# One chunk's input loaded as two halves through two DMA queues, with the parameters queued behind one half

## The chip, the cores and the metric

The kernel runs as the same program on 8 cores of one Trainium2 chip, in two dies of four. The batch of 16 sequences is divided, two to a core; no core needs anything from another. The metric is the device time of the slowest core, in microseconds (us).

## What is computed

A sequence has 256 positions of 128 channels. Each goes through one Mamba block with a small feed-forward part, and then through the sum of eight gated expert feed-forwards; there are layer norms between them. Cut to its core:

```python
def mamba(x):                                   # x: [L=256, 128]
    xi, z = split(x @ in_proj_w.T)              # 256 channels each
    xc = silu(causal_conv4(xi) + conv_b)
    dt, B, C = split(xc @ x_proj_w.T)           # ranks 8, 16, 16
    dt = softplus(dt @ dt_proj_w.T + dt_proj_b)
    h_t = exp(dt_t * A) * h_{t-1} + dt_t * B_t * xc_t       # 16 states
    y = (h . C) + D * xc
    return (y * silu(z)) @ out_proj_w.T

x = x + mamba(layernorm(x) * g1 + b1)
x = x + relu((layernorm(x) * g2 + b2) @ ffn_w1.T + ffn_b1) @ ffn_w2.T + ffn_b2
x = layernorm(x0 + x)                           # x0: what came in
x = layernorm(x + sum_e (silu(x @ Wg[e]) * (x @ Wu[e])) @ Wd[e])     # 8 experts
```

## The kernel before, in words

The two sequences of a core are its chunks, c = 0 and c = 1. A chunk of x lies in SBUF as `xf[:, c, j, :]`: 128 partitions hold positions, and j = 0, 1 is the lower and upper half of the 256 positions. The program of each engine is written out by hand and ordered by semaphores; from the scans on, tables (`PE_AT`, `DVE_AT`, `ACT_AT`, `POOL_AT`, `SP_AT`) interleave chunk 1's Mamba work with chunk 0's. The change is ahead of all tables, in the first ten microseconds of chunk 0:

- SyncE (SP) issues the loads: x of chunk 0 (L310, 128 KB), the input projection `win_sb` (L312, 256 KB), x of chunk 1 (L310), `xproj_sb`, `dtw` and the first expert weights. They follow one another on SP's DMA queue (q1 of the profile's page).
- ScalarE (ACT) issues two loads on its own DMA queue (q10): `par` (L746, 128x54, 27 KB), in which all small parameters are packed, and `b2_rows` (L747, 64 KB; the trace calls it `b_rows<-ffn_b`), which is first read near 48 us. Then it loads a table (L748), waits for `par`, takes the exponential of A_log (L751), loads another table (L752), negates (L754), and builds four diagonal matrices of convolution taps (`make_taps(1)`, L645). Only then comes `evac1(0)` (L641): it moves the transposed, normalized x from PSUM to `xnT` with the scale g1 and bias b1 out of `par`.
- VectorE (DVE) waits for x of chunk 0 and takes its statistics (`ln_stats`, L844: one `bn_stats` for each half j, then L848), GpSimd (POOL) makes the reciprocal root (L1086, L1088), DVE normalizes into `xn` (L854), and TensorE (PE) transposes it (L340). That is what `evac1(0)` waits for besides ACT's own earlier work.
- From `xnT` follow the input projection (`in_proj`, L362), the convolution (L368 on PE for one tile, L876 and L879 on DVE for the other), the projection to B, C and dt, the softplus (L672), and the 16 scans of chunk 0. PE runs matmuls on zeros (`wake`, L346) before and after the transposes of L340.

The order of these instructions on ACT is the order of the code, so `evac1(0)` can't pass the taps.

Of the kernel before, what the change touches and what calls it, by code (L numbers as in the profile page):

```python
# [11 lines left out]
P = 128  # L12
EPS = 1e-5
DMA = 16
# [55 lines left out]
def placed(table, start, end):  # L70
    for key in sorted((k for k, at in table.items() if start <= at < end), key=table.get):
        name, *numbers = key.split()
        yield name, [int(n) for n in numbers]


def build(nc, x, packed, win, xproj, dtproj, wout, w1, w2, ffn_b2, wg, wu, wd, bc_dram, out):
    NCH, L, DM = x.shape
    NE, _, FF = wg.shape
    NJ = L // P
    DI = win.shape[1] // 2  # L80
# [15 lines left out]
    with ExitStack() as ctx:  # L96
        def sb(name, shape, dt=F32):
            return ctx.enter_context(nc.sbuf_tensor(name, shape, dt))
# [4 lines left out]
        def sem(name):  # L103
            return ctx.enter_context(nc.semaphore(name))
# [5 lines left out]
        win_sb = sb("win_sb", [P, 2 * DI])  # L110
# [22 lines left out]
        xf = sb("xf", [P, NCH, NJ, DM])  # L133
# [48 lines left out]
        par_loaded, win_loaded = sem("par_loaded"), sem("win_loaded")  # L182
        xproj_loaded, dtw_loaded, tailw_loaded = sem("xproj_loaded"), sem("dtw_loaded"), sem("tailw_loaded")
        b2_loaded, xb_ready = sem("b2_loaded"), sem("xb_ready")
        x_loaded = [sem(f"x_loaded{c}") for c in range(NCH)]
        stage_loaded = [sem(f"stage_loaded{r}") for r in range(STAGE_RING)]
        wd_loaded = [sem(f"wd_loaded{e}") for e in range(NE)]
# [46 lines left out]
        def blk(j):  # L234
            return slice(j * P, (j + 1) * P)
# [28 lines left out]
        def since(eng, s, value):  # L264
            if value > 0:
                eng.wait_ge(s, value)
# [12 lines left out]
        @block.sync  # L279
        def _(sp):  # L280
            def load_expert(e):
                since(sp, w_hi_made, e - STAGE_RING + 1)
                since(sp, w_lo_made, e - STAGE_RING + 1)
                into = w_stage[:, e % STAGE_RING, :, :]
                done = stage_loaded[e % STAGE_RING]
                sp.dma_start(into[:, 0, :], wg[e, :, :]).then_inc(done, DMA)
                sp.dma_start(into[:, 1, :], wu[e, :, :]).then_inc(done, DMA)

            def load_down(e):
                sp.dma_start(w_down[:, e, :].rearrange("p (k d) -> p k d", d=DM),  # L290
                             wd[e, :, :].rearrange("(k p) d -> p k d", p=P)).then_inc(wd_loaded[e], DMA)

            def store_bc(c):
                sp.wait_ge(bc_rows, c + 1)
                sp.dma_start(bc_dram[c, :, :], bc_raw[:, :]).then_inc(bc_stored, DMA)
                sp.wait_ge(bc_stored, DMA * (c + 1))

            def load_b(c, q):
                g = c * NQ + q
                since(sp, w_ready, 2 * (g - B_RING) + 1)  # L300
                sp.dma_start(b_rep[:, g % B_RING, :].rearrange("p (i l) -> p i l", i=2),
                             bc_dram[c, 2 * q:2 * q + 2, :].unsqueeze(0).to_broadcast([P, 2, L])
                             ).then_inc(b_loaded[g % B_RING], DMA)

            def store(c):
                sp.wait_ge(res_ready, c + 1)
                sp.dma_start(out[c, :, :].rearrange("(j p) d -> p j d", p=P), res[:, c, :, :]).then_inc(stored, DMA)

            for c in range(NCH):
                sp.dma_start(xf[:, c, :, :], x[c, :, :].rearrange("(j p) d -> p j d", p=P)).then_inc(x_loaded[c], DMA)  # L310
                if c == 0:
                    sp.dma_start(win_sb[:, :], win).then_inc(win_loaded, DMA)  # L312
            sp.dma_start(xproj_sb[:, :, :], xproj.rearrange("(t p) n -> p t n", p=P)).then_inc(xproj_loaded, DMA)
            sp.dma_start(dtw[:, :], dtproj).then_inc(dtw_loaded, DMA)
            for e in range(STAGE_RING):
                load_expert(e)
            for name, numbers in placed(SP_AT, 0, 99):
                if name == "expert":
                    load_expert(*numbers)
                if name == "down":  # L320
                    load_down(*numbers)
                if name == "store_bc":
                    store_bc(*numbers)
                if name == "b":
                    load_b(*divmod(numbers[0], NQ))
                if name == "tail_weights":
                    sp.dma_start(wout_sb[:, :, :], wout.rearrange("(t p) n -> p t n", p=P)).then_inc(tailw_loaded, DMA)
                    sp.dma_start(w1_sb[:, :], w1).then_inc(tailw_loaded, DMA)
                    sp.dma_start(w2_sb[:, :, :], w2.rearrange("(k p) n -> p k n", p=P)).then_inc(tailw_loaded, DMA)
            for c in range(NCH):  # L330
                store(c)
            sp.wait_ge(stored, DMA * NCH)

        @block.tensor
        def _(pe):
# [223 lines left out]
            def beside(start, end):  # L559
                for name, (i, *_) in ((name, numbers or [0]) for name, numbers in placed(PE_AT, start, end)):  # L560
                    if name == "c":
                        spread_c(i)
                    if name == "conv":
                        conv(1, 0, ps_f[:, 0:L])
                        conv(1, 1, ps_f[:, L:2 * L])
                    if name == "z":
                        z(1, 0)
                        z(1, 1)
                    if name == "x_proj":
                        x_proj(1, ps_f)  # L570
                    if name == "dt_proj":
                        dt_proj(1, ps_f)
                    if name == "sum_chain":
                        sum_chain()
                    if name == "sum":
                        sum_last(i)
                    if name == "out_proj":
                        out_proj(1, ps_d[0])
                    if name == "turn_h":
                        turn23(1, 1, ps_d[1])  # L580
                    if name == "ffn1":
                        ffn1(1, i, (ps_c[0], ps_y)[i % 2])
                    if name == "ffn2":
                        ffn2(1, i, ps_d[0])
                    if name == "turn_x":
                        turn23(2, 1, ps_d[1])
                    if name == "turn_y":
                        turn4(ps_y)
# [46 lines left out]
        def _(act):  # L635
# [105 lines left out]
            def take_sum(c):  # L741
                act.wait_ge(down_done, (PAIRS, SPLITS.stop)[c])
                since(act, turned[3], c)
                fn(yT[:, :], ps_m[:, 0:L], ACT.Copy).then_inc(yT_ready, 1)

            act.dma_start(par[:, :], packed).then_inc(par_loaded, DMA)  # L746
            act.dma_start(b2_rows[:, :], ffn_b2).then_inc(b2_loaded, DMA)  # L747
            nc.scalar.preload_act_table_set("exp_and_others")  # L748
# [81 lines left out]
            for g in range(NCH * PAIRS):  # L830
                c, p = divmod(g, PAIRS)
# [7 lines left out]
        def _(dve):  # L839
            tt, ts = nc.vector.tensor_tensor, nc.vector.tensor_scalar  # L840

            def ln_stats(k, c, src):
                for j in range(NJ):
                    last = nc.vector.bn_stats(stats[:, k, c, j, :], src[:, blk(j)])  # L844
                last.then_inc(ln_steps[k], 1)
                dve.wait_ge(ln_steps[k], c + 1)
                for j in range(NJ):
                    last = nc.vector.bn_aggr(mv[:, k, c, j, :], stats[:, k, c, j, :])  # L848
                last.then_inc(ln_var[k], 1)
# [8 lines left out]
            def norm1(c):  # L858
                dve.wait_ge(x_loaded[c], DMA)
                ln_stats(0, c, flat(xf[:, c, :, :]))  # L860
# [81 lines left out]
            def norm2(c, src):  # L942
                dve.wait_ge(out_done, c + 1)
                if c:
                    tt(x1[:, :], flat(xf[:, c, :, :]), src[:, 0:L], ALU.add).then_inc(x1_ready, 1)
                    dve.wait_ge(x1_ready, 1)
                    src = x1
                ln_stats(1, c, src)
# [122 lines left out]
            for g in range(NCH * PAIRS):  # L1071
                c, p = divmod(g, PAIRS)
# [8 lines left out]
        def _(pool):  # L1081
# [33 lines left out]
            def add_bias():  # L1115
                pool.wait_ge(b2_loaded, DMA)
                for c in range(NCH):
                    pool.wait_ge(x_loaded[c], DMA)
                    tt(xb[:, c, :, :], xf[:, c, :, :], b2_rows[:, :].unsqueeze(1).to_broadcast([P, NJ, DM]),
                       ALU.add).then_inc(xb_ready, 1)  # L1120

# [104 lines left out]
```

## Time and profile before

| | us |
|---|---|
| median of 3 runs (161.3, 164.18, 164.4) | 164.18 |
| the profiled execution | 161.72 |
| its span on the slowest core (core 7) | 159.9 |
| spans of the 8 cores | 157.0 to 159.9 |
| PE busy in the span of core 7 | 140.6 (88%) |
| DVE, ACT, POOL busy | 110.9, 100.9, 93.8 |
| mean granted TensorE clock of the cores | 0.953 to 0.971 |

The profiled execution's time is 1.8 us more than its longest span. Busy times are of one core over its span; an engine that is busy 88% of the time isn't so at the start, where all of them wait for the first loads. In the timeline an instruction has its start, its duration, its engine and line, its operands, and in brackets how long its engine sat idle before it and what ended that. SPq and ACTq are the instructions that issue DMAs; a load's "us to landing" runs from its issue to its last semaphore increment.

### The profile page before, as it was taken

To read this page: it belongs to the slowest core of one execution; us is meant where nothing else is said; L and a number is where in the kernel's file an instruction comes from. 1 tells how busy PE (TensorE), PEld (TensorE's weight loads), DVE (VectorE), ACT (ScalarE), POOL (GpSimd) and SP (SyncE) were. 2 spreads that over 40 slices of the span, in tenths; PEclk is the share of its full clock that TensorE was granted. 3 is DMA by queue.
4 is the path that set the end of the run, shared out by engine and by line. 5 is a ranking of instruction groups with operands and counts; after the bars stand their busy time and mean duration, and the time that the engine had idled before them with its cause. 6 is when DMAs were issued, how large, how long until landed. Compare 5 with 4: busy or idle time off the path is not lost.

```text
span 159.9 us, 2662 instructions; the slowest of 8 cores (157.0 to 159.9 us)
## 1 busy us (share of the span) xinstructions
PE 140.6 (88%) x872; PEld 116.3 (73%) x872; DVE 110.9 (69%) x194; ACT 100.9 (63%) x194; POOL 93.8 (59%) x90
## 2 busy tenths in 40 slices
PE   7695489897589999978999999999789999999970
PEld 5473357553334979867989986789679999999970
DVE  1486899895997794699999738560647556776631
ACT  4787999799999848665576652025365655555510
POOL 4310659899689995999999999950234500200002
PEclk9999978999858999999999999999978999999998
DMA  5891689209998677200052000000000000001001
GB/s 87 202 284 37 54 231 210 104 13 165 255 237 212 131 178 192 106 0 0 0 157 46 2 0 4 0 0 0 0 4 0 0 0 0 4 0 37 0 2 33
DMA packets 11506, 11.94 MB, mean 75 GB/s; under 512 B 1213, under 2 KB 7397, under 8 KB 11493
## 3 DMA queue, kind: packets, MB, share of 16 engines
q1 hardware_dynamic: 11205, 11.68, 30.9%
q10 hardware_dynamic: 288, 0.09, 0.3%
q8 instruction: 7, 0.11, 0.3%
q14 instruction: 6, 0.05, 0.1%
HBM read 11.45 MB, written 0.33 MB: 74 GB/s over the span
## 4 chain that ended last, share of the span: by engine, by line
PE 43%; POOL 20%; DVE 12%; issue 10%; DMA 6%; ACT 4%; SPq 1%; POOLq 1%; DVEq 0%; ACTq 0%
POOL slots L1104 5%; POOL w_lo L1129 5%; DMA b_rep<-bc_dram 4%; POOL chain L1113 4%; PE ps_d L477 4%; PE ps_d L473 4%; PE ps_f L368 3%; PE ps_d L474 3%; POOL wd_lo L1135 3%; PE ps_y L423 3%; PE ps_f L514 3%; PE ps_f L513 3%; PE ps_f L512 3%; DVE xn L854 2%; DVE slots L922 2%
## 5 line engine op out<-in xcount | busy, mean ns | idle before, releaser
L1104 POOL TENSOR_TENSOR slots<-u,b_rep 128x512 f32<-128x512 f32 x31 | 39.0, 1276 | 13.3 <-DVE b_rep L915 8.4
L922 DVE TENSOR_TENSOR_SCAN slots<-ps_d,slots 128x512 f32<-128x512 f32 (+1 forms) x33 | 38.0, 1178 | 5.1 <-ACT ps_d L678 2.2
L473 PE MATMUL ps_d<-x_hi,w_lo 128*128 128x256 f32 x84 | 25.2, 300 | 2.3 <-DVE hm L982 1.1
L1086 POOL TENSOR_SCALAR ve<-mv 128x2 f32<-128x2 f32 x8 | 1.7, 218 | 41.1 <-DVE mv L848 41.1
L732 ACT ACTIVATE sg<-ps_d 128x512 f32<-128x512 f32 x21 | 12.5, 594 | 19.7 <-PE ps_d L477 19.7
L477 PE MATMUL ps_d<-x_lo,w_hi 128*128 128x256 f32 x84 | 23.7, 282 | 0.0
L474 PE MATMUL ps_d<-x_hi,w_hi 128*128 128x256 f32 x84 | 23.5, 280 | 0.0
L423 PE MATMUL ps_y<-slots,ident 128*128 128x512 f32 x30 | 17.7, 692 | 3.8 <-DVE slots L931 3.8
L982 DVE TENSOR_TENSOR hm<-sg,ps_d 128x512 f32<-128x512 f32 x21 | 14.3, 681 | 7.8 <-PE ps_d L477 6.4
L1129 POOL TENSOR_TENSOR w_lo<-w_stage,w_hi 128x1024 fp32r<-128x1024 f32 x8 | 18.9, 2373 | 0.0
L473 PEld LDWEIGHTS ps_d<-x_hi,w_lo 128*128 128x128 f32 x84 | 16.0, 191 | 3.7 <-issue 2.7
L931 DVE TENSOR_TENSOR slots<-slots,ps_c 128x512 f32<-128x512 f32 x25 | 16.2, 674 | 0.4 <-PE ps_c L397 0.2
L474 PEld LDWEIGHTS ps_d<-x_hi,w_hi 128*128 128x128 f32 x84 | 15.9, 190 | 0.3 <-issue 0.2
L477 PEld LDWEIGHTS ps_d<-x_lo,w_hi 128*128 128x128 f32 x84 | 15.9, 190 | 0.2 <-DVE x_lo L972 0.2
L1113 POOL TENSOR_TENSOR chain<-chain,slots 128x512 f32<-128x512 f32 x12 | 15.4, 1284 | 0.5
L678 ACT ACTIVATE ps_d<-dt,a_neg 128x255 f32<-128x255 f32 x36 | 15.0, 460 | 0.0
L1135 POOL TENSOR_TENSOR wd_lo<-w_down,wd_hi 128x512 fp32r<-128x512 f32 x8 | 10.6, 1329 | 6.5 <-ACT wd_hi L726 6.5
L516 PE MATMUL ps_f<-hm,w_down 128*128 128x256 f32 x56 | 14.4, 378 | 0.0
L473 PE MATMUL ps_c<-x_hi,w_lo 128*128 128x256 f32 x44 | 13.3, 302 | 0.0
L982 DVE TENSOR_TENSOR hm<-sg,ps_c 128x512 f32<-128x512 f32 x11 | 7.5, 684 | 8.4 <-PE ps_c L477 6.8
L732 ACT ACTIVATE sg<-ps_c 128x512 f32<-128x512 f32 x11 | 6.5, 594 | 10.0 <-PE ps_c L477 10.0
L697 ACT ACTIVATE ps_d<-dA 128x512 f32<-128x512 f32 x14 | 8.3, 599 | 6.8 <-DVE slots L922 6.7
(171 smaller groups left out, 339.8 us busy)
## 6 DMA issues: line engine op xcount, KB each, us to landing
b_rep<-bc_dram SPq DMA_DIRECT2D x14, 256.0 KB, 7.2
w_stage<-wg SPq DMA_DIRECT2D x8, 256.0 KB, 5.4
w_stage<-wu SPq DMA_DIRECT2D x8, 256.0 KB, 7.4
w_down<-wd SPq DMA_DIRECT2D x8, 256.0 KB, 8.1
w_sb<-w SPq DMA_DIRECT2D x2, 256.0 KB, 7.2
xf<-x SPq DMA_DIRECT2D x2, 128.0 KB, 3.9
win_sb<-win SPq DMA_DIRECT2D x1, 256.0 KB, 4.7
out<-xn SPq DMA_DIRECT2D x2, 128.0 KB, 1.9
```

The source lines that it names most:

```text
L423: mm(ps_y[:, :], ident[:, :], slot(n), start=False, stop=False).then_inc(y_summed, 1)
L473: mm(dst[:, tile(i)], w_lo[:, e, part, f], x_hi[:, c, :], start=True, stop=False)
L474: mm(dst[:, tile(i)], w_hi[:, e, part, f], x_hi[:, c, :], start=False, stop=False)
L477: last = mm(dst[:, tile(i)], w_hi[:, e, part, f], x_lo[:, c, :], start=False, stop=True)
L732: fn(sg[:, p % 2, :], gate_bank(g)[:, :], ACT.Silu).then_inc(silu_ready, 1)
L922: nc.vector.tensor_tensor_scan(slot(g)[:, at], decay(g)[:, at], slot(g)[:, at], 0.0, ALU.mult, ALU.add).then_inc(scanned, 1)
L931: tt(both(slot(g)), both(slot(g)), twice(bank[:, tile(n % 2)]), ALU.mult).then_inc(read_out, 1)
L982: tt(hm[:, p % 2, :], sg[:, p % 2, :], up_bank(g)[:, :], ALU.mult).then_inc(hm_ready, 1)
L1104: tt(both(slot(g)), both(u[:, c, :]), twice(b_rep[:, q % B_RING, tile(g % 2)]), ALU.mult).then_inc(w_ready, 1)
L1113: tt(chain[:, :], chain[:, :], slot(NS + n), ALU.add).then_inc(chained, 1)
L1129: tt(w_lo[:, e, :, :], w_stage[:, e % STAGE_RING, :, :], w_hi[:, e, :, :].bitcast(F32), ALU.subtract).then_inc(w_lo_made, 1)
L1135: tt(wd_lo[:, e, :], w_down[:, e, :], wd_hi[:, e, :].bitcast(F32), ALU.subtract).then_inc(wd_lo_made, 1)
```

## The change

Chunk 0's x is loaded by two DMAs of 64 KB: the lower half (j = 0) by SP, in the place where the whole was, and the upper half (j = 1) by ACT, ahead of `par`. `par` and `b2_rows` move one place back in ACT's queue. A new semaphore `x_upper` counts the upper half. DVE waits for it between the two `bn_stats` of chunk 0, and POOL before it adds the bias to chunk 0's x (`add_bias`, near 48 us).

```diff
+        x_upper = sem("x_upper")
@@ SyncE
-            for c in range(NCH):
-                sp.dma_start(xf[:, c, :, :], x[c, :, :].rearrange("(j p) d -> p j d", p=P)).then_inc(x_loaded[c], DMA)
-                if c == 0:
-                    sp.dma_start(win_sb[:, :], win).then_inc(win_loaded, DMA)
+            sp.dma_start(xf[:, 0, 0, :], x[0, 0:P, :]).then_inc(x_loaded[0], DMA)
+            sp.dma_start(win_sb[:, :], win).then_inc(win_loaded, DMA)
+            sp.dma_start(xf[:, 1, :, :], x[1, :, :].rearrange("(j p) d -> p j d", p=P)).then_inc(x_loaded[1], DMA)
             sp.dma_start(xproj_sb[:, :, :], xproj.rearrange("(t p) n -> p t n", p=P)).then_inc(xproj_loaded, DMA)
@@ ScalarE
+            act.dma_start(xf[:, 0, 1, :], x[0, P:2 * P, :]).then_inc(x_upper, DMA)
             act.dma_start(par[:, :], packed).then_inc(par_loaded, DMA)
             act.dma_start(b2_rows[:, :], ffn_b2).then_inc(b2_loaded, DMA)
@@ VectorE, ln_stats
                 for j in range(NJ):
+                    if k == 0 and c == 0 and j == 1:
+                        dve.wait_ge(x_upper, DMA)
                     last = nc.vector.bn_stats(stats[:, k, c, j, :], src[:, blk(j)])
@@ GpSimd, add_bias
                     pool.wait_ge(x_loaded[c], DMA)
+                    if c == 0:
+                        pool.wait_ge(x_upper, DMA)
```

The order of ACT's first instructions, with the semaphores that each waits for, is this before:

```order
1 L746 DMA par<-packed 128x54
2 L747 DMA b_rows<-ffn_b 128x128
3 L748 ACT_TABLE_LOAD
4 L751 ACTIVATE a_exp_sb<-par 128x32 [waits par_loaded]
5 L752 ACT_TABLE_LOAD
6 L754 ACTIVATE a_neg<-a_exp_sb 128x32 [waits a_exp]
7 L645 ACTIVATE tap_diag<-ident,par 128x128 [waits ident_made]
8 L645 ACTIVATE tap_diag<-ident,par 128x128 x3
9 L641 ACTIVATE xnT<-ps_d,par 128x256 [waits par_loaded,turned0]
```

and this now:

```order
1 L747 DMA xf<-x 128x128
2 L748 DMA par<-packed 128x54
3 L749 DMA b_rows<-ffn_b 128x128
4 L750 ACT_TABLE_LOAD
5 L753 ACTIVATE a_exp_sb<-par 128x32 [waits par_loaded]
6 L754 ACT_TABLE_LOAD
7 L756 ACTIVATE a_neg<-a_exp_sb 128x32 [waits a_exp]
8 L646 ACTIVATE tap_diag<-ident,par 128x128 [waits ident_made]
9 L646 ACTIVATE tap_diag<-ident,par 128x128 x3
10 L642 ACTIVATE xnT<-ps_d,par 128x256 [waits par_loaded,turned0]
```

Every load of ACT stands one place later, and the work between `par` and `xnT` is what it was. DVE's first instructions are now these (rows 5 and 6 are the two halves of chunk 0):

```order
4 L1007 MEMSET dA 128x28
5 L848 BN_STATS stats<-xf 128x6 [waits x_loaded0]
6 L848 BN_STATS stats<-xf 128x6 [waits x_upper]
7 L852 BN_AGGR mv<-stats 128x2 [waits ln_steps0]
8 L852 BN_AGGR mv<-stats 128x2
9 L858 TENSOR_SCALAR xn<-xf,mv,rstd 128x128 [waits ln_rstd0]
```

Nothing moved there; the wait on the second `bn_stats` is new.

## Rows read from the trace of the kernel before

**Rows 1.** The cores: span and mean granted TensorE clock of three of them.

```profile
core 1: 158.8 us, clock 0.964
...
core 5: 157.0 us, clock 0.962
...
core 7: 159.9 us, clock 0.953
```

**Rows 2.** Timeline of core 7, the first loads and all the way to the input projection.

```profile
0.72 0.45 ACTq L746 DMA_DIRECT2D par<-packed  x1
...
0.73 0.43 SPq L310 DMA_DIRECT2D xf<-x  x1
...
1.20 0.49 ACTq L747 DMA_DIRECT2D b_rows<-ffn_b  x1
1.21 0.45 SPq L312 DMA_DIRECT2D win_sb<-win  x1
...
1.72 1.28 ACT L748 ACT_TABLE_LOAD   x1 [1.72 <-issue]
...
3.50 0.23 ACT L751 ACTIVATE a_exp_sb<-par 128x32 f32<-128x32 f32 x1 [0.49 <-DMA par<-packed]
...
3.68 0.49 DVE L844 BATCH_NORM_STATS2 stats<-xf 128x6 f32<-128x128 f32 x2 [2.61 <-DMA xf<-x]
...
5.17 1.26 ACT L645 ACTIVATE tap_diag<-ident,par 128x128 f32<-128x128 f32 x4
...
6.25 0.44 PE L340 MATMUL ps_d<-ident,xn 128*128 128x128 f32 x2 [0.93 <-DVE xn L854]
...
6.73 0.56 ACT L641 ACTIVATE xnT<-ps_d,par 128x256 f32<-128x256 f32 x1 [0.30 <-PE ps_d L340]
...
7.44 1.10 PE L362 MATMUL ps_d<-xnT,win_sb 128*128 128x256 f32 x4 [0.31 <-ACT xnT L641]
```

**Rows 3.** The chain that ended last, its first load: start us, us, what.

```profile
0.73 2.93 DMA xf<-x
```

**Rows 4.** DMA issues of core 7: size and median us from issue to landing.

```profile
xf<-x SPq DMA_DIRECT2D x2, 128.0 KB, 3.9
win_sb<-win SPq DMA_DIRECT2D x1, 256.0 KB, 4.7
...
b_rows<-ffn_b ACTq DMA_DIRECT2D x1, 64.0 KB, 5.2
...
par<-packed ACTq DMA_DIRECT2D x1, 27.0 KB, 2.8
```

**Rows 5.** The same for `win_sb` and `b_rows` on core 5.

```profile
win_sb<-win SPq DMA_DIRECT2D x1, 256.0 KB, 3.1
...
b_rows<-ffn_b ACTq DMA_DIRECT2D x1, 64.0 KB, 3.3
```

**Rows 6.** The same on core 2.

```profile
win_sb<-win SPq DMA_DIRECT2D x1, 256.0 KB, 5.4
...
b_rows<-ffn_b ACTq DMA_DIRECT2D x1, 64.0 KB, 5.6
```

**Rows 7.** Line L672, the softplus: on core 7, min/median/max ns, first and last start.

```profile
L672 ACT ACTIVATE dt<-ps_y,par x2: 468/472/477, 14.2 to 14.6; 128x256 f32<-128x256 f32 x2
```

**Rows 8.** The same line on core 1.

```profile
L672 ACT ACTIVATE dt<-ps_y,par x2: 468/472/477, 16.0 to 16.4; 128x256 f32<-128x256 f32 x2
```

**Rows 9.** The same line on core 5.

```profile
L672 ACT ACTIVATE dt<-ps_y,par x2: 467/470/474, 14.2 to 14.6; 128x256 f32<-128x256 f32 x2
```

**Rows 10.** Core 1's timeline: the transposes and `xnT`.

```profile
6.49 0.44 PE L340 MATMUL ps_d<-ident,xn 128*128 128x128 f32 x2 [1.60 <-DVE xn L854]
...
6.96 0.57 ACT L641 ACTIVATE xnT<-ps_d,par 128x256 f32<-128x256 f32 x1 [0.29 <-PE ps_d L340]
```

**Rows 11.** Busy time in a stretch, core 1: mean granted clock (PEclk) before the DMA share.

```profile
7.50:10.50 3.00, 2.83 (x7) 2.32 (x8) 1.15 (x6) 1.57 (x7) 0.93 (x2) 0.51 0.93 294
```

**Rows 12.** The same stretch on core 7.

```profile
7.50:10.50 3.00, 3.00 (x14) 2.63 (x15) 1.81 (x4) 2.13 (x7) 0.93 (x2) 1.00 1.03 273
```

## The prediction

> **What bounds the kernel now.** The overview of the page says that PE is busy for 88% of the span, but an average says nothing of the ten microseconds that the change touches. So I read the chain of waits first: it begins with a DMA, the load of chunk 0's x [rows 3], 2.93 us from issue to landing, and everything behind it hangs on it. Then the timeline of the slowest core [rows 2]. The reader should see two strands there that meet in the ScalarE instruction that writes `xnT`:
>
> - the x strand: x is issued at 0.73 and landed near 3.66, DVE starts its statistics at 3.68, PE ends the transposes at 6.25 + 0.44 = 6.69, and `xnT` starts at 6.73. From landing to `xnT` that is 3.05 us.
> - the parameter strand: `par` is issued at 0.72 and landed 2.8 us later [rows 4], ACT takes its exponential at 3.50, and its four tap diagonals end at 5.17 + 1.26 = 6.43. From `par` to the end of the taps that is 2.93 us.
>
> ACT then sat idle for 0.30 us before `xnT`. So the parameter strand is hidden, but only by 0.30 us: the change shortens one strand and puts the other one back in its queue.
>
> Third, the DMA issues by line [rows 4 to 6], for what a load costs in second place on ACT's queue. Fourth, other cores, for what a late start does to the end [rows 1, 7 to 10], and the granted clock of the stretch behind `xnT` [rows 11, 12].
>
> **The x strand: what it may gain.** No row shows 64 KB loaded first. On the same core 27 KB took 2.8 us and 128 KB took 2.93 us [rows 3, 4], so nearly all of it doesn't depend on the size, and half of x should land 0 to 0.13 us sooner. To that comes an overlap: the two `bn_stats` took 0.49 us together [rows 2], and if the lower half is there sooner, up to 0.25 of it lies ahead of the upper half's landing. Gain: 0 to 0.4 us. On the other side the upper half now shares its time with the 256 KB of `win_sb`, issued 0.49 us behind it; I allow 0.3 us of loss for that. I take a gain of 0.1 us. The extra wait on DVE has nothing behind it that isn't in the strand already. The extra wait on POOL comes near 48 us, when x has long landed: nothing.
>
> Rows 3 and 4 show only that the size matters little. The Trainium skill (DMA: Bandwidth & Descriptors, section Issuing engines are not separate DMA queues) speaks against the change: DMAs of SyncE and ScalarE run on the same 16 DMA engines and interleave, so that a second issuer saves issue time alone. By that rule the term is 0, by the rows it is 0 to 0.4.
>
> **The parameter strand: what it costs.** ACT issues `par` second, at about 1.20, where it issued `b2_rows` before [rows 2], 0.48 us later than now. ACT's own queue gets one more issue of 0.49 us ahead of the first table load, which now would end at 1.72 + 0.49 + 1.28 = 3.49 instead of 3.00. `par` isn't there sooner than that, so this is hidden. What remains is how long a load in that place takes.
>
> - Lower end: as long as `par` took in first place, 2.8 us. It lands at 4.0, the taps end at 4.0 + 2.93 = 6.93, and `xnT` starts 0.2 us later than before.
> - Upper end: as long as the load took which has that place now, `b2_rows`, 5.2 us on core 7 [rows 4]. It lands at 6.4, the taps end at 9.33, `xnT` is 2.6 us late.
>
> I take a value near the upper end, by the row that it is nearest to: the place in the queue, the issue time and the neighbour are those of `b2_rows`. That load isn't slow by its size (64 KB against 256 KB of `win_sb`). It landed just behind `win_sb` on every core that I read: 4.7 and 5.2 on core 7, 3.1 and 3.3 on core 5, 5.4 and 5.6 on core 2 [rows 4 to 6]. Whatever holds `win_sb` holds what is issued beside it, and `par` has as many rows (128) as `b2_rows`. They are shorter (216 against 512 bytes), so I put `par` at 5.0 us: landed at 6.2, taps ended at 9.13, `xnT` at 9.13 instead of 6.73: **+2.4 us**. The x strand would have been ready at 6.6 and waits; its gain is worth nothing here.
>
> The Trainium skill has a rule for this (the same page, section Queues, rings and completion order): each DMA engine takes turns between the queues that have work for it, packet by packet. By that rule `par` would land with `win_sb`, at 1.21 + 4.7 = 5.9, and `xnT` would be 2.1 us late; the pairs of rows 4 to 6 agree with it to 0.2 to 0.5 us.
>
> **From `xnT` to the end.** Only PE's `in_proj` waits for `xnT` [rows 2], and behind it stand the convolution, DVE's four steps and the softplus, none of which has anything else to do meanwhile. Core 1 shows what a late start is worth: its softplus starts at 16.0 against 14.2 on core 5 [rows 8, 9], 1.8 us later, and its span is 158.8 against 157.0 [rows 1], 1.8 us longer. So I count the delay in full. Core 7 is a warning: its softplus starts at 14.2 like core 5's [rows 7, 9], yet it ends 2.9 us later; its granted clock was 0.953 against 0.962 [rows 1]. Moves of 1 to 3 us by the clock alone are possible.
>
> **Sum:** x strand 0 (hidden), parameter strand +2.4, POOL 0, ACT's issue 0: +2.4 us. On the profiled execution's 161.72 that is 164.1, on the median of the three runs shown 166.6. The profiled execution lies near the lowest of those runs (161.3), the median near the highest. I take the mean of the four times, 162.9, and so **165.3 us**. A measurement of this kernel can tell about 2%, 3.3 us, from no change; +2.4 is 1.5%.
>
> **Rivals.**
>
> 1. *`par` isn't held by `win_sb`; the x strand stays the longer one.* It would be so if `par`'s short rows pass ahead of `win_sb`'s first ones. The place is `par`'s landing; the point from which it decides is 3.8 us, since 6.73 - 2.93 = 3.80: sooner, and ACT is still ahead of the transposes, and the gain of the x strand reaches `xnT`. Price: -0.4 to +0.2 us. For it: 27 KB is little, and in first place it took 2.8 us. Against it: `b2_rows` never landed before `win_sb`. From the base of 162.9 it gives 162.5 to 163.1. This is the case that isn't slower.
> 2. *The clock falls in the longer pause of PE.* On core 1 PE sat idle for 1.60 us ahead of the transposes, on core 7 for 0.93 [rows 2, 10]. Core 1 then had a granted clock of 0.51 from 7.5 to 10.5, about the lower level (1.2 GHz), core 7 had 1.00 [rows 11, 12]. Core 1's `xnT` started 0.23 us later than core 7's, but its softplus 1.8 us later: the low clock cost 1.6 us there. If `par` lands late, PE reaches `in_proj` 2.4 us later than its 7.44 [rows 2] and has no more work ahead of it than now. Price: 2.4 + 1.6 = 4.0 us, 2.5%, that is 166.9. Against it: cores 1 and 7 both end within 1.1 us of one another [rows 1], so what is lost early may be spared later.
> 3. *The clock turns out better on the slowest core.* All cores end like core 5, 2.9 us sooner than core 7, with no delay by `par`: 160.0. Nothing in the change aims at it.
>
> **Chances.** Forecast (`par` late, full delay, 0.7 to 2.6 us) 0.55; rival 1 0.27; rival 2 0.15; rival 3 0.03. The lower edge of the forecast, 0.7, is what a landing like core 5's 3.3 gives: 1.2 + 3.3 + 2.93 = 7.43. Its own range is 162.4 (161.72 + 0.7) to 166.8 (164.18 + 2.6). The range with rival 1 on a low execution and most of rival 2 is 161.6 to 167.2. Slower by over 2%: most of rival 2 and the upper edge of the forecast, 0.20. Faster by over 2%: 0.03. Within 2%: 0.77.
>
> **What the profile of the changed kernel would show.** The wait of the exponential of A_log on `par` grows from 0.49 us to about 2.7 (landing 6.2 less the table's end at 3.49), and `xnT` starts near 9.1 with no wait on PE before it. `par`'s row in the DMA issues says 5.0 us and stands within 0.5 of `win_sb`. The first x landing is 2.8 to 2.9 us after issue, and the statistics start 0 to 0.2 us sooner. The softplus starts near 16.6 (14.2 + 2.4), or 18 with a low clock behind `xnT`. The chain that ended last begins with `par` and no longer with x. I would be wrong by rival 1 if the exponential starts before 3.8, and wrong on the path to the end if it starts near 6 and the spans still don't grow.

## The result and the profile after

The changed kernel is slower: 166.69 us median of 6 runs (165.01 to 167.76) against 163.94 of 6 runs of the kernel before (161.3 to 164.4). The ratio is 1.021, with a 95% interval of 1.016 to 1.026: 3.4 us, where +2.4 was forecast. (All ratios here compare the fast runs of both kernels alone, which is why this one isn't the quotient of the medians, 1.017.) The slowdown is clear of no change; whether it is over 2% the interval leaves open. The profiled execution took 166.57 us; its spans go from 157.7 to 164.8 us, the slowest is core 1. The cores now spread over 7 us, and the view of the cores shows it:

```profile
core 1: 164.8 us, clock 0.942
...
core 7: 157.7 us, clock 0.960
```

The chain that ended last begins otherwise than in [rows 3] (start us, us, what; core 1): with the parameters, no longer with x, and it stays on them for 5.36 us.

```profile
1.16 5.36 DMA par<-packed
...
6.54 0.23 ACT a_exp_sb L753
...
6.79 1.28 ACT L754
...
8.22 1.26 ACT tap_diag L646 x4
9.48 0.46 ACT xnT L642
...
10.07 2.05 PE ps_d L363 x4
...
12.97 3.26 PE ps_d L369 x8
```

The timeline of core 1 answers to [rows 2]:

```profile
0.72 0.41 ACTq L747 DMA_DIRECT2D xf<-x  x1
...
1.16 0.46 ACTq L748 DMA_DIRECT2D par<-packed  x1
1.17 0.42 SPq L312 DMA_DIRECT2D win_sb<-win  x1
...
3.50 0.49 DVE L848 BATCH_NORM_STATS2 stats<-xf 128x6 f32<-128x128 f32 x2 [2.44 <-DMA xf<-x]
...
6.08 0.44 PE L341 MATMUL ps_d<-ident,xn 128*128 128x128 f32 x2 [0.59 <-DVE xn L858]
...
6.54 0.23 ACT L753 ACTIVATE a_exp_sb<-par 128x32 f32<-128x32 f32 x1 [3.13 <-DMA par<-packed]
...
9.38 0.55 ACT L642 ACTIVATE xnT<-ps_d,par 128x256 f32<-128x256 f32 x1
...
10.07 2.05 PE L363 MATMUL ps_d<-xnT,win_sb 128*128 128x256 f32 x4 [3.12 <-ACT xnT L642]
```

The transposes end at 6.52, and `xnT` starts only at 9.38, when ACT is through with the taps. `par` took 5.4 us and landed just behind `win_sb`, as `b2_rows` did in [rows 4 to 6] (DMA issues of core 1, size, us to landing):

```profile
win_sb<-win SPq DMA_DIRECT2D x1, 256.0 KB, 5.1
...
xf<-x ACTq DMA_DIRECT2D x1, 64.0 KB, 2.9
xf<-x SPq DMA_DIRECT2D x1, 64.0 KB, 2.8
...
par<-packed ACTq DMA_DIRECT2D x1, 27.0 KB, 5.4
```

The second loss stands in the same chain. The four matmuls of `in_proj` took 2.05 us where they took 1.10 in [rows 2]; the granted clock of core 1 was at half behind them (columns: stretch, its length, busy us and count of PE, PEld, DVE, ACT, POOL, granted clock, DMA share, GB/s):

```profile
10.50:14.00 3.50, 3.50 (x9) 2.74 (x9) 1.73 (x4) 2.13 (x7) 0.00 (x0) 0.50 0.42 155
```

PE had been idle for 3.12 us ahead of them. The softplus of this core starts at 19.7:

```profile
L673 ACT ACTIVATE dt<-ps_y,par x2: 467/471/475, 19.7 to 20.1; 128x256 f32<-128x256 f32 x2
```

Seven of the eight cores show a mean granted clock of 0.60 to 0.75 between 7.5 and 14 us; before it was three. The eighth, core 7, had `par` after 3.2 us (`win_sb`: 3.0), `in_proj` at full speed, and the shortest span.

To compare kernels I take from each trace two starts, as means over the eight cores, that of `xnT` and that of the first softplus, and the distance between them. In the kernel with no low clock before 24 us (e8 below) that distance is 7.5 us; what is above it I count as lost by PE's clock. Each trace is one execution, while the ratios come from several.

| kernel | `xnT` | softplus | distance | ratio to before (95%) |
|---|---|---|---|---|
| before | 6.75 | 14.87 | 8.1 | 1 |
| after | 8.47 | 17.84 | 9.4 | 1.021 (1.016 to 1.026) |
| e1 par first | 8.68 | 17.62 | 8.9 | 1.027 (1.020 to 1.033) |
| e2 halves on SP | 7.62 | 16.41 | 8.8 | 1.010 (1.006 to 1.015) |
| e3 b2 ahead | 8.31 | 17.62 | 9.3 | 1.014 (1.004 to 1.025) |
| e4 after, wakes | 8.53 | 16.06 | 7.5 | 1.013 (1.006 to 1.020) |
| e5 par on SP | 7.11 | 14.94 | 7.8 | none (4 runs, median 164.59) |
| e6 win waits for par | 7.21 | 14.90 | 7.7 | 1.002 (0.997 to 1.007) |
| e7 before, wakes | 6.76 | 14.26 | 7.5 | 0.999 (0.995 to 1.003) |
| e8 before, more wakes | 6.77 | 14.28 | 7.5 | 1.002 (0.998 to 1.007) |
| e9 win waits for half | 7.08 | 15.33 | 8.3 | 1.001 (0.995 to 1.008) |
| e10 evac first | 6.12 | 13.72 | 7.6 | 0.997 (0.993 to 1.001) |
| e11 before, few wakes | 6.86 | 16.61 | 9.8 | 1.017 (1.012 to 1.022) |
| e12 evac first, wakes | 6.10 | 13.70 | 7.6 | 0.996 (0.992 to 1.001) |

### The profile page after: what moved, and what is told of

Its sections match the earlier page's. It is cut to its first block, busy times and chain, and to the rows that moved or that the text cites. A ratio compares the mean times of both kernels' runs of the same rounds, so it can differ in the third digit from the quotient of the medians.

```text
span 164.8 us, 2663 instructions; the slowest of 8 cores (157.7 to 164.8 us)
## 1 busy us (share of the span) xinstructions
PE 141.9 (86%) x872; PEld 117.1 (71%) x872; DVE 108.8 (66%) x194; ACT 100.7 (61%) x194; POOL 94.5 (57%) x90
## 4 chain that ended last, share of the span: by engine, by line
PE 38%; POOL 23%; DMA 11%; issue 9%; ACT 9%; DVE 5%; SPq 1%; POOLq 1%; DVEq 0%; ACTq 0%
POOL slots L1108 8%; DMA b_rep<-bc_dram 7%; POOL w_lo L1135 5%; POOL chain L1117 4%; ACT ps_d L679 4%; PE ps_d L478 3%; PE ps_d L474 3%; DMA par<-packed 3%; PE ps_d L475 3%; POOL wd_lo L1141 3%; PE ps_f L515 2%; PE ps_f L514 2%; PE ps_f L513 2%; PE ps_d L369 2%; PE ps_c L459 2%
## 5 line engine op out<-in xcount | busy, mean ns | idle before, releaser
L424 PE MATMUL ps_y<-slots,ident 128*128 128x512 f32 x30 | 16.8, 661 | 3.1 <-DVE slots L935 3.1
L1135 POOL TENSOR_TENSOR w_lo<-w_stage,w_hi 128x1024 fp32r<-128x1024 f32 x8 | 19.4, 2434 | 0.0
L478 PE MATMUL ps_c<-x_lo,w_hi 128*128 128x256 f32 x44 | 12.2, 278 | 0.0
```

Of the source, the lines that this page charges most:

```text
L424: mm(ps_y[:, :], ident[:, :], slot(n), start=False, stop=False).then_inc(y_summed, 1)
L478: last = mm(dst[:, tile(i)], w_hi[:, e, part, f], x_lo[:, c, :], start=False, stop=True)
L1135: tt(w_lo[:, e, :, :], w_stage[:, e % STAGE_RING, :, :], w_hi[:, e, :, :].bitcast(F32), ALU.subtract).then_inc(w_lo_made, 1)
```

## The experiments

Theory: whatever is issued beside `win_sb` in second place on ACT's queue is held until `win_sb` is through; `par` there makes `xnT` late, and PE's longer pause then costs its clock.

**e1: the parameters first, the upper half second.**

```diff
-            act.dma_start(xf[:, 0, 1, :], ...).then_inc(x_upper, DMA)
             act.dma_start(par[:, :], packed).then_inc(par_loaded, DMA)
+            act.dma_start(xf[:, 0, 1, :], ...).then_inc(x_upper, DMA)
```

> The changed kernel with ACT's first two loads exchanged: the parameters first, the upper half of x second. Theory (what is issued second on ACT's queue at about 1.2 us is held until win_sb, issued beside it on SP, is through; which load that is doesn't matter): the parameters land 2.4 to 3.0 us after issue again, and the upper half of x takes their lot, 3.2 to 5.4 us from issue. The statistics of x start at 4.4 to 6.6, xnT 3.05 us later at 7.5 to 9.6, and the time is about that of the changed kernel, 165 to 167.5. Rival (only loads of many short rows are held, or the parameters for a reason of their own): the upper half lands 2.8 us after issue, near 4.0, xnT at 7.1, and the time is that of the kernel before, 163.5 to 164.5.

Measured: 166.94 us, as slow as the changed kernel. The DMA issues of its core 1:

```profile
win_sb<-win SPq DMA_DIRECT2D x1, 256.0 KB, 5.1
...
xf<-x ACTq DMA_DIRECT2D x1, 64.0 KB, 5.3
...
par<-packed ACTq DMA_DIRECT2D x1, 27.0 KB, 2.5
```

The two loads have exchanged their lots. Over the cores the upper half took 3.2 to 5.3 us, 0.2 to 0.3 more than `win_sb` on each. It is the place, not the load. (`xnT` is late here by another strand: it is x that comes late, and no longer `par`.)

**e2: both halves on SP, the parameters first on ACT.**

```diff
+            sp.dma_start(xf[:, 0, 1, :], ...).then_inc(x_upper, DMA)
             sp.dma_start(win_sb[:, :], win).then_inc(win_loaded, DMA)
@@ ScalarE
-            act.dma_start(xf[:, 0, 1, :], ...).then_inc(x_upper, DMA)
```

> x in two halves, but both issued by SP ahead of win_sb, with the parameters first on ACT as in the kernel before. Theory (the place behind win_sb's rows is what costs, not the cut in two): the upper half, issued at 1.2, goes out ahead of win_sb on the same queue and lands by 3.7 to 4.0; xnT at 6.8 to 7.1; time as before, 163.5 to 164.5. Rival (two DMAs for x and a second wait cost by themselves): statistics start after 4.2 and the time is over 165.

Measured: 1.0% slower, and neither expectation held as written. The upper half comes late even ahead of `win_sb` (core 6, second issue on SP at 1.18):

```profile
2.78 0.29 DVE L848 BATCH_NORM_STATS2 stats<-xf 128x6 f32<-128x128 f32 x1 [1.71 <-DMA xf<-x]
5.06 0.29 DVE L848 BATCH_NORM_STATS2 stats<-xf 128x6 f32<-128x128 f32 x1 [1.99 <-DMA xf<-x]
```

The lower half is there at 2.8, the upper one at 5.06, so the cut costs when the second half is issued second. Over the cores the upper half took 2.7 to 3.9 us. `xnT` is 0.9 us late on the mean, against 1.9 in e1. Being ahead of `win_sb` on its own queue helps, but less than I thought: some 0.9 us of delay were left, and PE lost speed in the longer wait too (distance 8.8).

So `win_sb` in front or beside isn't all that can hold a load. What this core's DMA engines moved in that time (the last column is GB/s) shows something else, a stretch in which hardly anything moved although the upper half and `win_sb` had both been issued and neither had landed:

```profile
2.50:3.00 0.50, 0.50 (x5) 0.36 (x3) 0.22 (x1) 0.47 (x2) 0.16 (x1) 1.00 2.65 224
3.00:3.50 0.50, 0.50 (x4) 0.38 (x3) 0.07 (x1) 0.48 (x2) 0.00 (x0) 1.00 0.53 12
3.50:4.00 0.50, 0.50 (x4) 0.32 (x3) 0.00 (x0) 0.50 (x1) 0.00 (x0) 1.00 0.00 0
4.00:4.50 0.50, 0.50 (x4) 0.37 (x3) 0.00 (x0) 0.50 (x1) 0.00 (x0) 1.00 0.18 51
4.50:5.00 0.50, 0.50 (x4) 0.38 (x3) 0.00 (x0) 0.49 (x3) 0.00 (x0) 1.00 0.90 343
```

The kernel before has such a dip too (core 7 moved 17 GB/s between 4.0 and 4.5 us). No run here shows its cause.

**e3: the kernel before with ACT's two loads exchanged, x untouched.**

```diff
+            act.dma_start(b2_rows[:, :], ffn_b2).then_inc(b2_loaded, DMA)
             act.dma_start(par[:, :], packed).then_inc(par_loaded, DMA)
-            act.dma_start(b2_rows[:, :], ffn_b2).then_inc(b2_loaded, DMA)
```

> The kernel before, x whole on SP, with nothing changed but the order of ACT's two loads: b2_rows first, the parameters second. Theory (the parameters' place is the whole loss): they land 3.2 to 5.4 us after their issue at 1.2, xnT starts at 7.4 to 9.6 although x lands as in the kernel before, and the time is that of the changed kernel, 166 to 167.5. Rival (the upper half of x on ACT's queue does the harm): time as before, 163.5 to 164.5.

Measured: 1.4% slower. Core 0:

```profile
win_sb<-win SPq DMA_DIRECT2D x1, 256.0 KB, 4.6
b_rows<-ffn_b ACTq DMA_DIRECT2D x1, 64.0 KB, 2.9
...
par<-packed ACTq DMA_DIRECT2D x1, 27.0 KB, 4.8
```

With x as it was, the parameters' place alone gives a late `xnT` (8.31 on the mean), a distance of 9.3 and a loss. Whether it is the whole loss or only a part of it the interval (1.004 to 1.025, few runs) doesn't say.

**e4: the changed kernel with 18 instead of 4 matmuls on zeros behind the transposes.**

```diff
             turn1(0, ps_d[2])
-            wake(4, ps_y)
+            wake(18, ps_y)
```

> The changed kernel with 18 instead of 4 matmuls on zeros behind the transposes of chunk 0, so that PE works until about 9.0 us instead of 7.0 while it waits for xnT. Theory (the loss is the late start plus TensorE's clock, which falls in that pause): xnT starts as late as in the changed kernel, but the granted clock behind it stays at 1.00, the softplus starts up to 1.6 us sooner than in the changed kernel, and the time is 164.5 to 165.7. Rival (the clock is lost once in any case, at this place or at another): the time stays at 166 to 167.5.

Measured: 164.48 us; 1.3% above before instead of 2.1%. Core 5, the timeline and the stretch behind:

```profile
9.24 0.55 ACT L642 ACTIVATE xnT<-ps_d,par 128x256 f32<-128x256 f32 x1
...
9.93 1.10 PE L363 MATMUL ps_d<-xnT,win_sb 128*128 128x256 f32 x4 [1.69 <-ACT xnT L642]
```

```profile
10.50:14.00 3.50, 3.45 (x18) 2.71 (x17) 2.79 (x8) 2.90 (x9) 0.00 (x0) 1.00 0.41 156
```

`xnT` is as late as in the changed kernel (9.24 here, 9.38 on its core 1), but `in_proj` takes 1.10 us again, and the softplus comes 1.8 us sooner on the mean. So the loss has two parts. By the ratios 2.1 us are left with the clock kept (1.3% of 163) and 1.3 us went with it, but the two intervals (1.006 to 1.020 here, 1.016 to 1.026 for the changed kernel) overlap: the split is an estimate, and e11 has to show that the clock costs time at all.

**e11: the other side of e4, the kernel before with less for PE to do while it waits.**

```diff
-            wake(20, ps_y)
+            wake(8, ps_y)
             turn1(0, ps_d[2])
-            wake(4, ps_y)
```

> The kernel before with 8 instead of 20 matmuls on zeros ahead of the transposes and none behind them: loads and ACT's order are untouched, PE pauses longer. Theory (a pause of PE there makes the clock fall behind xnT, and this by itself costs about 1.3 us of the changed kernel's loss): xnT starts at 6.4 to 7.0 as in the kernel before, most cores show a granted clock of 0.5 to 0.8 between 7.5 and 10.5, the softplus starts 1.6 us later, time 164 to 165.5. Rival (what falls early is spared later, as on three cores of the kernel before): the softplus is late, and the time stays within 0.5 us of the kernel before.

Measured: 1.7% slower (1.012 to 1.022), with every load and ACT's order as in the kernel before and `xnT` 0.1 us later on the mean. So the clock alone costs time, 2.8 us here where I had expected 1.3. That is more than its share in the change: the distance is 9.7, in the changed kernel 9.4. Core 7, timeline, then line L362 (min/median/max ns), then the stretch:

```profile
5.98 0.69 PE L340 MATMUL ps_d<-ident,xn 128*128 128x128 f32 x2 [3.05 <-DVE xn L853]
...
7.42 2.05 PE L362 MATMUL ps_d<-xnT,win_sb 128*128 128x256 f32 x4 [0.75 <-ACT xnT L640]
```

```profile
L362 PE MATMUL ps_d<-xnT,win_sb x4: 634/634/767, 7.4 to 8.8; 128*128 128x256 f32 x4
```

```profile
7.50:14.00 6.50, 6.50 (x19) 5.12 (x20) 3.27 (x9) 2.99 (x10) 0.69 (x1) 1.00 0.67 203
```

The matmuls took 634 ns where the kernel before has this:

```profile
L362 PE MATMUL ps_d<-xnT,win_sb x4: 377/378/454, 7.4 to 8.2; 128*128 128x256 f32 x4
```

Yet the granted clock of the stretch reads 1.00. My expectation of 0.5 to 0.8 in that column was wrong, and the column can't be trusted this early: the transposes already took 0.69 us instead of 0.44, so PE wasn't at full speed ahead of the stretch either, and the duration of one matmul tells it.

**e7 and e8: the kernel before with more for PE to do.** e7 has 26 instead of 20 matmuls on zeros ahead of the transposes; e8 has besides:

```diff
+            wake(6, ps_y)
             dt_proj(0, ps_y)
...
             spread_c(1)
+            pe.wait_ge(dt_ready, NT)
+            wake(11, ps_y)
```

> The kernel before with 26 instead of 20 matmuls on zeros ahead of the transposes of chunk 0, which fills PE's pause of 0.5 to 1.9 us there. Theory (a pause of PE ahead of the transposes is what lets the clock fall at 7.5 on three cores of the kernel before): no core shows a low clock between 7.5 and 11, their softplus starts 1.6 us sooner, and since the slowest core isn't one of them the time falls by 0 to 1 us. Rival: the low clock comes at another place and nothing changes.

> As e7_before_wakes, and besides 6 matmuls on zeros ahead of chunk 0's dt projection and 11 behind the spreading of the first C rows, where PE waits for VectorE (13 to 17 us). Theory (the low clock of 15 to 25 us comes from PE's pauses at 12 to 17): the granted clock from 14 to 24 us is 1.00 on most cores instead of 0.66 to 0.90, and the time is 1 to 2.5 us below the kernel before. Rival (DVE, ACT and POOL set the pace there): the clock rises and the time stays within 0.5 us.

Measured: 0.999 and 1.002, no difference that can be told, although both did to PE's clock what they should. In e7 no core loses its clock behind `xnT` and the softplus is 0.6 us sooner on the mean; in e8 all eight cores read 1.00 from 14 to 24 us (0.66 to 1.00 before). Core 0 of e8:

```profile
14.00:24.00 10.00, 7.88 (x42) 5.84 (x41) 8.56 (x11) 9.78 (x20) 5.91 (x5) 1.00 0.55 125
```

ACT is busy for 9.78 of those 10 us and PE for 7.88: the rival of e8 holds, PE isn't what sets the pace there. What e7 won at the softplus wasn't seen at the end. That doesn't contradict e4 and e11: 0.6 us (0.4%) lies inside e7's interval (0.995 to 1.003), and e7 sped up three cores, none of which was the slowest in the kernel before's trace, while e4 and e11 changed at least seven.

**e5: the parameters on SP's queue, behind the lower half and ahead of `win_sb`.**

```diff
+            sp.dma_start(par[:, :], packed).then_inc(par_loaded, DMA)
             sp.dma_start(win_sb[:, :], win).then_inc(win_loaded, DMA)
@@ ScalarE
-            act.dma_start(par[:, :], packed).then_inc(par_loaded, DMA)
```

> The changed kernel with the parameters moved from ACT's queue to SP's, between the lower half of x and win_sb; they are issued second all the same, near 1.2, but ahead of win_sb, which is issued 0.5 us later. Theory (what holds a load is win_sb's rows going out beside it, not the second place): the parameters land 2.4 to 3.1 us after issue, near 4.0, xnT starts at 6.6 to 7.2, and the time is that of the kernel before, 162 to 164.5. Rival (any load in second place takes 3.2 to 5.4 us): xnT at 7.4 to 9.6 and 166 to 167.5.

Measured: the parameters took 2.1 to 3.5 us, between the two theories but nearer the first; `xnT` at 7.11 on the mean. The median of 4 runs is 164.59 (before: 163.04), too few for a ratio: what e5 shows is in its trace, and its time decides nothing.

**e6: SP waits for the parameters before it issues `win_sb`.**

```diff
             sp.dma_start(xf[:, 0, 0, :], x[0, 0:P, :]).then_inc(x_loaded[0], DMA)
+            sp.wait_ge(par_loaded, DMA)
             sp.dma_start(win_sb[:, :], win).then_inc(win_loaded, DMA)
```

> The changed kernel, but SP waits for the parameters' landing before it issues win_sb and everything behind it; the loads of ACT stand as in the changed kernel. Theory (win_sb beside it holds the parameters): they land 2.4 to 2.9 us after their issue at 1.2, by 4.1, and xnT starts at 6.7 to 7.1. win_sb then comes late itself, at 7 to 9, and in_proj waits for it: time 163.5 to 166. Rival (the place behind the upper half on ACT's own queue): the parameters still take 3.2 to 5.4 us and everything is later than in the changed kernel, over 167.

Measured: 1.002 (0.997 to 1.007), by this ratio the loss is gone. The medians of all runs differ by more, 164.37 (12 runs) against 163.04, so that some part of it may be left. Core 1:

```profile
win_sb<-win SPq DMA_DIRECT2D x1, 256.0 KB, 3.3
...
par<-packed ACTq DMA_DIRECT2D x1, 27.0 KB, 3.2
```

`par` took 3.0 to 3.3 us on all eight cores, where the changed kernel has 3.2 to 5.4: its spread came from SP's loads, `win_sb` or those behind it, which this edit delays together. What stays of the second place by itself is the later issue and 0.4 us (on the mean 3.2 us against 2.8 in first place in the kernel before). `win_sb`, issued at 4.2 to 4.5, lands at 6.9 to 7.7, later than `xnT` starts on some cores but ahead of `in_proj`, which begins 0.7 us after `xnT` as before.

**e9 and e10: a version that could beat both.** e9 lets SP wait for the lower half only; e10 besides takes the transposed x out of PSUM ahead of the taps:

```diff
+            sp.wait_ge(x_loaded[0], DMA)
             sp.dma_start(win_sb[:, :], win).then_inc(win_loaded, DMA)
@@ ScalarE, e10 only
+            evac1(0, ps_d[2])
+            act.wait_ge(ident_made, 1)
+            make_taps(1)
+            copy_in(0, ps_d[1])
             act.wait_ge(a_exp, 1)
             fn(a_neg[:, :, :].rearrange("p t n -> p (t n)"), ...)
-            act.wait_ge(ident_made, 1)
-            make_taps(1)
-            evac1(0, ps_d[2])
-            copy_in(0, ps_d[1])
             make_taps(0)
```

> The changed kernel, but SP waits for the landing of the lower half of x (near 2.8) before it issues win_sb and what follows, so that neither the parameters nor the upper half have win_sb's rows beside them. Theory (win_sb beside them is most of the parameters' delay): they land 3.0 to 3.3 us after their issue at 1.2, as when win_sb waited for them; win_sb lands near 6, ahead of xnT at 7.1 to 7.3; time as in the kernel before, within 0.5% (162.2 to 163.9). Rival: win_sb, issued at 2.8 instead of 3.9, still reaches the parameters' last rows and they take over 3.5 us: 164 to 166.

> As e9_win_after_half, and ACT moves the transposed x to xnT ahead of the tap diagonals instead of behind them (the negation of the exponential goes behind both). The parameter strand up to xnT is then 1.28 us of table load and 0.23 us of exponential instead of 2.93 us. Theory (the strand is ACT's own order behind the parameters): xnT starts at 5.8 to 6.1, in_proj at about 6.6, 0.8 us sooner than in the kernel before; the taps end 0.4 us after in_proj's first tile, so that 0.3 to 0.8 us are left at the softplus, and the time is 0.3 to 0.8 us below the kernel before, which is hardly more than can be measured. Rival (win_sb, now issued late, holds in_proj, or the clock's falls outweigh it): no gain or a loss of up to 1 us.

Measured: e9 1.001 (0.995 to 1.008), the time as expected; `par` took 2.1 to 3.6 us, a wider spread than the 3.0 to 3.3 that I expected, and four cores ran `in_proj` at the lower clock (distance 8.3). e10 has a ratio of 0.997 (0.993 to 1.001), median 162.19. Its core 6:

```profile
4.03 0.23 ACT L754 ACTIVATE a_exp_sb<-par 128x32 f32<-128x32 f32 x1 [0.61 <-DMA par<-packed]
...
5.91 0.56 ACT L643 ACTIVATE xnT<-ps_d,par 128x256 f32<-128x256 f32 x1 [0.35 <-PE ps_d L342]
...
6.62 1.10 PE L364 MATMUL ps_d<-xnT,win_sb 128*128 128x256 f32 x4 [0.31 <-DMA win_sb<-win]
```

On this core and on core 5 `xnT` waits for the transposes again. On the other six the parameter strand still ends last, shortened as it is: there `xnT` follows ACT's second table load, latest on core 3:

```profile
4.96 0.23 ACT L754 ACTIVATE a_exp_sb<-par 128x32 f32<-128x32 f32 x1 [1.56 <-DMA par<-packed]
5.21 1.28 ACT L755 ACT_TABLE_LOAD   x1
...
6.51 0.57 ACT L643 ACTIVATE xnT<-ps_d,par 128x256 f32<-128x256 f32 x1
```

The softplus is 1.15 us sooner than before on the mean, and about 0.5 us of it reaches the end, inside the uncertainty.

**e12: e10 with the wakes of e8.**

> e10_evac_first with the two groups of matmuls on zeros of e8_before_more_wakes (6 ahead of chunk 0's dt projection, 11 behind the spreading of the first C rows). Theory (xnT early and no low clock up to 24 us add up): xnT at 5.9 to 6.5, softplus near 13.7, granted clock 1.00 from 14 to 24 us, time 0.5 to 1.5 us below the kernel before. Rival (behind the softplus VectorE, ScalarE and GpSimd set the pace, and the wakes are worth nothing, as in e8_before_more_wakes): the same as e10_evac_first, 0 to 0.7% below the kernel before.

Measured: 0.996 (0.992 to 1.001), median 161.97: like e10, as its rival says; the granted clock from 14 to 24 us was 1.00 on five cores of the eight and 0.86 to 0.90 on the others. Two kernels with the same early `xnT` came out 0.3 to 0.4% below the kernel before; neither alone is clear of no change.

## Why the prediction missed

The time, 166.69, lies in the range (161.6 to 167.2), but "within 2%", what can't be told from no change, had 0.77, and the kernel became slower by 2.1%, clear of no change. That the time lies in the range is no merit of the sum: its upper end came from the highest base and the fullest delay and from rival 2, and a cost that the sum left out filled it. Step by step:

- **The parameter strand: right.** Forecast for `par`: 5.0 us, just behind `win_sb`. Measured: 3.2 to 5.4, within 0.2 to 0.4 of it on every core. `xnT` was forecast at 9.13; it started at 9.38 on the slowest core and at 8.47 on the mean, 1.7 us later than before. e1, e3 and e6 show the cause: the place and what SP loads beside it. What the Trainium skill states (DMA: Bandwidth & Descriptors, section Queues, rings and completion order), that a DMA engine takes turns between the queues that have work, agrees with e1, where the load beside `win_sb` landed within 0.3 us of it, and with e6. It doesn't explain e2, where the upper half went ahead of `win_sb` on the same queue and still took up to 3.9 us.
- **The x strand: right in sign, the term was mis-sized.** I took a gain of 0.1 and bounded it by 0.4. The statistics started at 3.10 on the mean against 3.67: 0.57 us. I had read from [rows 3, 4] that the size hardly matters, at most 0.13 us; a first load of half the size landed about 0.7 us sooner (e2: its statistics began at 2.95). Both queues carried the halves at once (2.1 to 2.9 us to landing), while in e2 the second half on SP's own queue took 2.7 to 3.9 us and was issued only 0.45 us later. The rule of the Trainium skill (DMA: Bandwidth & Descriptors, section Issuing engines are not separate DMA queues) that a second issuer saves issue time alone doesn't describe this load. As predicted the gain was hidden in the changed kernel; in e10 it comes into play on the two cores whose `xnT` waits for the transposes.
- **From `xnT` to the end: this step failed.** The sum counted the delay once and the clock at zero, and put the clock into a rival with 0.15. Measured: the distance from `xnT` to the softplus grew from 8.1 to 9.4 us on the mean, and to 10.3 on the slowest core, where the softplus started at 19.7 and not at 16.6 or 18. By e4 1.3 of the 3.4 us are the clock's (an estimate, as said there), which is the 1.0 us by which the sum was short and a little more. The rival's price of 1.6 us was too small for the slowest core, 10.3 less 7.5 = 2.8. I took as comfort that core 1 of the kernel before lost its clock and still ended early. But three of eight cores had lost it then and none was the slowest, seven lost it now, and the metric is the slowest core. When all eight lose it, with the loads untouched, the time grows by 1.7% (e11). The two terms weren't alternatives: waiting for the late `xnT` is the pause in which PE loses its clock, since work for PE in that pause kept it (e4).
- **The delay in full: held, as far as the intervals tell.** With the clock kept (e4) `xnT` is 1.8 us later than before on the mean, and the time is 2.1 us longer (1.0 to 3.3). Over the kernels the time follows the mean start of the softplus: it came 3.0, 2.8, 1.5, 2.8, 1.2 and 1.7 us later than before in the changed kernel, e1, e2, e3, e4 and e11, and the time grew by 3.4, 4.4, 1.7, 2.3, 2.1 and 2.8 us.
- **POOL's wait and ACT's extra issue: nothing, right.** ACT's first table load ended at 3.40, and `par` landed on no core before that.
- **Rival 1** (`par` not held): refuted. Its point, a landing by 3.8, was reached on no core; the earliest exponential started at 4.33, on core 7, where `win_sb` itself came early.

What stays open: why `win_sb` takes 3.0 us on some cores and 5.1 on others of one execution, and what the dip in the DMA traffic near 3 to 4.5 us is; how the 3.4 us divide exactly between the delay and the clock; and why what e7 and e8 win early doesn't come out at the end, beyond that other engines are busier there and that 0.6 us is less than these runs can tell.

## What to carry to other kernels

Read what a load costs in its new place from the load that has that place now, with its neighbour on the other queue; the size said little there, where 27 KB took as long as 256 KB. When two strands meet with 0.3 us of slack, look at which instruction order is behind the second one: moving one instruction ahead of the taps made `xnT` start 1.0 us sooner on the mean (e10 against e9), while cutting the load left it waiting for the parameters. In the time that gain isn't clear of nothing. A delay in front of PE is to be priced together with the clock that PE loses while it waits, in one sum and for all cores.

## What the runs showed of the hardware

- 27 KB and 64 KB in second place on ACT's queue landed 3.2 to 5.6 us after issue when 256 KB were issued beside them on the other queue (before, after, e1, e3), and 3.0 to 3.3 us (27 KB) when those waited (e6).
- Two halves of 64 KB on two queues landed 2.1 to 2.9 us after issue, 128 KB on one queue 2.6 to 3.2 us, and of two halves on one queue the second 2.7 to 3.9 us (e2).
- PE at the lower level took 634 ns for a matmul that takes 378, while the granted clock of that early stretch still read 1.00 (e11).
- A low clock ahead of the softplus on all eight cores cost the kernel 2.8 us (e11, 2.0 to 3.5); undoing it on three cores (e7), or from 14 to 24 us on all (e8), gained nothing that could be measured.
